# Pacing the two expert dispatches and reordering the work around them in a two-layer mixture-of-experts kernel

## The diff under test

Each dispatch's indirect DMA now waits for the shared expert's progress (`s_hidden`, which starts at 2 and counts the steps that VectorE has done). The last two shared steps (`LATE`) are moved behind the slots on all engines, and the return of the last chunk waits for them in place of the slots. The last two chunks' logits go ahead of the transposes of those chunks, and VectorE copies the last turned even chunk later. The small SiLU for the modulation becomes an exponential on ScalarE behind the first two squares, and add, reciprocal and multiply on VectorE. Six idle matmuls ahead of the return of layer 0 are gone.

```diff
+        LATE = 2
...
             def returned(l):
-                sp.wait_ge(q["s_x"], NCH)
+                sp.wait_ge(q["s_x"], NCH - 1)
...
                 for n in range(NCH):
+                    if n == NCH - 1:
+                        sp.wait_ge(q["s_up"], NCH * MOE[l]["NH"])
...
                 ln(c["ln"], X, c["ready_pe"], lambda k: route(k - 3) if k >= 3 else None, at=LN_AT3)
-                for k in range(NCH - 3, NCH):
-                    route(k)
+                route(NCH - 3)
+                logits(NCH - 2)
+                logits(NCH - 1)
+                turn_rows(NCH - 2)
+                turn_rows(NCH - 1)
...
+                early = NCH * NH - LATE
...
-                for j in range(1, NCH * NH):
+                for j in range(1, early):
                     shared_in(j)
...
-                shared_out(NCH * NH - 1)
+                shared_out(early - 1)
...
-                pe.wait_ge(q["s_x"], NCH)
+                pe.wait_ge(q["s_x"], NCH - 1)
...
@@ behind the slots, TensorE @@
+                for j in range(early, NCH * NH):
+                    shared_in(j)
+                for j in range(early, NCH * NH):
+                    shared_out(j)
...
-            idle(6, 0)
             for k in range(AHEAD):
                 turn_back(0, k)
+            pe.wait_ge(RS[0]["s_x"], NCH)
...
@@ ScalarE @@
-            nc.scalar.activation(sc[:, :, :], cT[:, :, :], ACT.Silu).then_inc(mod_silu, 1)
+            def exp_c():
+                act.wait_ge(ld_c[0], 32)
+                nc.scalar.activation(sc[:, :, :], cT[:, :, :], ACT.Exp, scale=-1.0).then_inc(mod_silu, 1)
...
-            ln(LN_MODA0)
+            ln(LN_MODA0, ahead=exp_c)
...
@@ behind the slots, ScalarE @@
+                for j in range(NCH * NH - LATE, NCH * NH):
+                    shared_silu(j)
...
@@ VectorE @@
+            def silu_c():
+                dve.wait_ge(ld_c[0], 32)
+                dve.wait_ge(mod_silu, 1)
+                nc.vector.tensor_scalar(sc[:, :, :], sc[:, :, :], 1.0, None, ALU.add).then_inc(mod_silu, 1)
+                dve.wait_ge(mod_silu, 2)
+                nc.vector.reciprocal(sc[:, :, :], sc[:, :, :]).then_inc(mod_silu, 1)
+                dve.wait_ge(mod_silu, 3)
+                nc.vector.tensor_tensor(sc[:, :, :], sc[:, :, :], cT[:, :, :], ALU.mult).then_inc(mod_silu, 1)
...
-                keep_rows(NCH - 2)
...
                 link(nc.vector.reduce_max(top, cand, AX_X))
+                keep_rows(NCH - 2)
...
-                shared_next(NCH * NH - todo[0])
-                add_shared(NCH - 1)
+                shared_next(NCH * NH - LATE - todo[0])
+                if added[0] < NCH - 1:
+                    add_shared(NCH - 2)
...
@@ behind the slots, VectorE @@
+                shared_next(LATE)
+                add_shared(NCH - 1)
...
@@ GpSimd, the dispatch @@
                 for n in range(TILES):
+                    pool.wait_ge(q["s_hidden"], n * 7 // 8 + 3 if l else min(n * 2 // 3 + 1, NCH * c["NH"] + 2 - LATE))
                     nc.gpsimd.indirect_dma_start(sorted_rows[l][:, :], bass.IndirectOffsetOnAxis(pos[:, n:n + 1], 0),
                                                  rows[l][:, n, :], None).then_inc(q["dispatched"], 16)
```

More of the change, by code:

```diff
@@ L345, in modulation @@
                 pe.wait_ge(ld_c[l], 32)
-                pe.wait_ge(mod_silu, 1)
+                pe.wait_ge(mod_silu, 4)
                 for m in range(6):
@@ L589, in moe, with logits @@
                 down_f = (down[:, :, :, :] if l == 0 else down).rearrange("p e j d -> p (e j d)")
-                def route(k):
+                def logits(k):
                     pe.wait_ge(ln_out, LNO + 8 * c["ln"] + k + 1)
@@ L598, in route, with turn_rows @@
                         m.then_inc(q["logits"], 1)
+                def turn_rows(k):
                     if k >= 2:
@@ L604, in route @@
                     m.then_inc(q["xt"], 1)
+                def route(k):
+                    logits(k)
+                    turn_rows(k)
                 ln(c["ln"], X, c["ready_pe"], lambda k: route(k - 3) if k >= 3 else None, at=LN_AT3)
-                for k in range(NCH - 3, NCH):
-                    route(k)
+                route(NCH - 3)
[3 more added lines that the diff above has]
+                turn_rows(NCH - 1)
                 def shared_in(j):
@@ L837, in _, with ln @@
                 nc.scalar.sem_inc(RS[l]["s_silu"], 2)
-            act.wait_ge(ld_c[0], 32)
-            nc.scalar.activation(sc[:, :, :], cT[:, :, :], ACT.Silu).then_inc(mod_silu, 1)
-            def ln(call, between=None, at=LN_AT, late=False, first=0, last=NCH):
+            def exp_c():
+                act.wait_ge(ld_c[0], 32)
+                nc.scalar.activation(sc[:, :, :], cT[:, :, :], ACT.Exp, scale=-1.0).then_inc(mod_silu, 1)
+            def ln(call, between=None, at=LN_AT, late=False, first=0, last=NCH, ahead=None):
                 def square(k):
@@ L848, in ln @@
                 square(first + 1)
+                if ahead:
+                    ahead()
                 for k in range(first, last):
@@ L971, in moe, with shared_silu @@
                     nc.scalar.activation(expl, less, ACT.Exp).then_inc(r_exp, 1)
-                for j in range(NCH * NH):
+                def shared_silu(j):
                     act.wait_ge(q["s_gate"], j + 1)
@@ L976, in moe @@
                     nc.scalar.activation(sqb[:, j % 2, :], PS[:, j % 2, :], ACT.Silu).then_inc(q["s_silu"], 1)
+                for j in range(NCH * NH - LATE):
+                    shared_silu(j)
                 def silu(k):
@@ L1128, in ln @@
                 settle_chunk(last - 1)
+            silu_c()
             ln(LN_MODA0, H, mod[:, 0, 1, :], mod[:, 0, 0, :], ahead=lambda k: modulate(0) if k == 1 else None)
@@ L1299, in moe @@
                 keep_rows(NCH - 4)
-                keep_rows(NCH - 2)
                 dve.wait_ge(q["logits"], 1)
                 lgt = PS[:, 6, 0:256].rearrange("p (n e) -> p n e", e=8)
-                todo = [0]
+                todo, added = [0], [0]
                 def shared_next(n):
@@ L1312, in shared_next @@
                                                 ALU.mult).then_inc(q["s_hidden"], 1)
-                        if j and j % NH == 0:
+                        if j // NH > added[0]:
                             add_shared(j // NH - 1)
@@ L1321, in add_shared @@
                     m.then_inc(q["s_x"], 1)
+                    added[0] = t + 1
                 done = [0]
@@ L1429, in moe @@
                         columns[k + 3] = first_column(k + 3)
+                shared_next(LATE)
+                add_shared(NCH - 1)
             def add_routed(l, k):
                 dve.wait_ge(RS[l]["back"], k + 1)
+                if k == NCH - 1:
+                    dve.wait_ge(RS[l]["s_x"], NCH)
                 for b in range(BPC):
```

## What the kernel has to compute

```python
mod = (_silu(L0_c) @ L0_wmod).reshape(L0_c.shape[0], 6, 1, -1)
...
h = _layernorm(x, axis=-1) * (1 + cb) + sb
# layer 0: top-1 of 8 experts, hidden 256, plus a shared expert
logits = x_ @ router.T
onehot = jax.nn.one_hot(jnp.argmax(logits, axis=-1), router.shape[0], dtype=x.dtype)
y = jnp.einsum('bc,be->bc', ye, onehot)     # in effect: each token's own expert
ys = jax.nn.silu(x_ @ w_gate_s.T) * (x_ @ w_up_s.T) @ w_down_s.T
x = x + gb * (y + ys)
# layer 1: the same with hidden 512, the routed part weighted by 2 * the top probability
x = x + gb * (ALPHA * top1_val[..., None] * routed + shared)
```

## Where the time went without the edit

| what | us |
|---|---|
| median of 3 runs | 1077.01 (1076.02 to 1081.6) |
| the profiled execution's own time | 1069.84 |
| its span | 1068.1 |
| TensorE matmul busy | 957.6 (90%) |
| VectorE, ScalarE, GpSimd busy | 638.3, 555.4, 452.2 |
| share of the chain that ended last: TensorE, issue, unknown queue | 76%, 5%, 3% |
| TensorE at L623, idle put down to "issue", over the whole run | 19.8 in 2 pieces |
| ScalarE table load at L862 | starts at 7.71, takes 1.28 |
| first squares of the first layer norm, behind that load | start at 9.01 |

### Profiler output for the unedited kernel

The page is one execution under the profiler, slowest core; times in us unless marked ns, Lnnn a source line. Parts: engine busy times, 40 slices in busy tenths (PEclk is TensorE's granted clock), DMA queues, the critical chain, the costliest instruction groups (busy, mean ns, idle before and its releaser), DMA issues.

```text
span 1068.1 us, 21606 instructions
## 1 busy us (share of the span) xinstructions
PE 957.6 (90%) x7428; PEld 610.4 (57%) x7428; DVE 638.3 (60%) x2100; ACT 555.4 (52%) x1079; POOL 452.2 (42%) x682
## 2 busy tenths in 40 slices
PE   7999999999989989999848998799979958989995
PEld 3566777777643333346316884466646423489994
DVE  3789899998628868726314454777744512344443
ACT  5536676776766455645103554477765201245551
POOL 1146777777517747400742551155530370023331
PEclk9999999999999999999969999999999978999998
DMA  6600000000020000300120243000000011011115
GB/s 213 204 2 3 2 2 3 2 2 3 2 89 0 0 1 0 128 30 1 48 63 23 76 139 88 1 2 2 2 1 1 25 54 33 1 29 46 52 31 170
DMA packets 32602, 42.02 MB, mean 39 GB/s; under 512 B 6960, under 2 KB 26800, under 8 KB 31632
## 3 DMA queue, kind: packets, MB, share of 16 engines
q1 hardware_dynamic: 27952, 31.26, 9.4%
q0 software_dynamic: 4544, 9.38, 2.7%
HBM read 29.16 MB, written 16.66 MB: 43 GB/s over the span
## 4 chain that ended last, share of the span: by engine, by line
PE 76%; DVE 7%; ACT 6%; issue 5%; another core or an unknown queue 3%; DMA 2%; POOL 1%; SPq 0%; DVEq 0%; POOLq 0%; ACTq 0%
PE PS L679 5%; PE PS L431 5%; PE PS L473 4%; PE PS L669 4%; PE PS L662 4%; PE PS L623 4%; PE PS L327 4%; PE PS L336 3%; PE PS L444 3%; PE PS L614 3%; PE PS L616 3%; PE PS L533 2%; PE PS L784 2%; PE PS L424 2%
## 5 line engine op out<-in xcount | busy, mean ns | idle before, releaser
L1609 POOL DMA_INDIRECT token_rows<-xnb,slot_in x78 | 74.6, 956 | 190.7 <-ACT xnb L990 183.4
L890 ACT ACTIVATE pw<-PS 128x384 f32<-128x384 f32 x256 | 111.6, 488 | 71.5 <-PE PS L453 68.8
L1544 POOL TENSOR_SCALAR_AFFINE_SELECT pw<-pw 128x256 f32<-128x256 f32 x256 | 104.6, 432 | 75.6 <-ACT pw L890 73.3
L1148 DVE CUSTOM_DVE_ANT_0 PS<-PS,above 128x256 f32<-128x256 f32 x256 | 115.8, 452 | 23.0 <-PE PS L424 22.8
L1596 POOL TENSOR_TENSOR XS<-XS,N 128x512 f32<-128x512 f32 x64 | 81.1, 1294 | 54.6 <-DVE N L1226 33.8
L431 PE MATMUL PS<-kf,qm 32*128 32x256 f32 x512 | 103.6, 426 | 0.5 <-POOL qm L1553 0.5
L976 ACT ACTIVATE sqb<-PS 128x512 f32<-128x512 f32 x48 | 28.5, 597 | 139.9 <-PE PS L614 87.7
L1400 DVE TENSOR_TENSOR rsb<-sqb,PS 128x256 f32<-128x256 f32 (+1 forms) x78 | 43.3, 555 | 92.6 <-PE PS L669 50.7
L1311 DVE TENSOR_TENSOR rsb<-sqb,PS 128x512 f32<-128x512 f32 x48 | 32.8, 688 | 104.6 <-PE PS L616 49.0
L1566 POOL TENSOR_SCALAR_AFFINE_SELECT pw<-pw 128x256 f32<-128x256 f32 x128 | 55.9, 471 | 69.1 <-ACT pw L1033 69.1
L1150 DVE CUSTOM_DVE_ANT_0 PS<-PS,above 128x128 f32<-128x128 f32 x256 | 84.5, 330 | 0.0
(11 more groups left out here) (211 smaller groups left out, 2377.0 us busy)
## 6 DMA issues: line engine op xcount, KB each, us to landing
sorted_rows<-empty_rows_dram SPq DMA_DIRECT2D x2, 2535.0 KB, 14.6
slot_in<-sorted_rows SPq DMA_DIRECT2D x78, 65.0 KB
N<-token_rows SPq DMA_DIRECT2D x16, 256.0 KB, 5.0
X<-xT_dram SPq DMA_DIRECT2D x8, 256.0 KB, 4.9
ATT<-gate_dram SPq DMA_DIRECT2D x1, 2048.0 KB
XS<-down_dram SPq DMA_DIRECT2D x1, 2048.0 KB
H<-up_dram SPq DMA_DIRECT2D x1, 2048.0 KB
out_dram<-X SPq DMA_DIRECT2D x8, 256.0 KB, 3.0
```

The lines of the kernel that those rows point to most:

```text
L890: nc.scalar.activation(pw[:, w % 2, j + n, :], PS[:, A_PST + (2 * v + n) % 3, 0:3 * P], ACT.Exp).then_inc(a_p, 1)
L1148: nc.vector.tensor_tensor_reduce(x[:, 0:SEQ], x[:, 0:SEQ], above[:, :], 1.0, -3e38, ALU.add, ALU.max, mx[:, t // 8 % 2, 1, j, g:g + 1])
L1544: m = nc.gpsimd.affine_select(x[:, :, SEQ * k:SEQ * k + P], x[:, :, SEQ * k:SEQ * k + P], [[0, 2], [1, P]], ALU.is_ge, 0.0, base=0, channe ...
```

## Timing with the edit

The kernel now needs 4.8% less time.

The changed kernel takes 1025.88 us (1023.17 to 1030.46) against 1079.24 us (1076.02 to 1081.6): a ratio of 0.9519, with a 95% interval of 0.9485 to 0.9554. Ratios in this document are estimated from fast runs alone and can differ by some thousandths from the quotient of the two medians. The profiled spans are 1068.1 and 1022.8 us, 45.3 us apart, and it is these 45.3 us that the traces can place; the kernel before, run 18 times beside the experiments, had a median of 1069.09 us and spread from 1063.31 to 1080.47 us.

A forecast was written before the change was run, and what follows sets the result against it. TensorE was taken to bound the kernel. Savings of 14.7 us (layer 0), 25 (layer 1), some 0.7 a layer (logits) and about 1.5 (start) came near 43, less 3 held back: 1037 us, range 1026 to 1058.

The forecast's parts named there:

- the dense burst of dispatches: Mixture blocks: GpSimd's 32 dispatches, one per 1.26 us, were taken as the cause of stands such as 11.88 us.
- That during the burst all other engines are stopped: Mixture blocks: while GpSimd sends its 32 dispatches, all other engines stand for stretches such as 11.88 us, releaser unnamed.
- That the sends of results in the slots, one per 1.74 us, stop nobody: Slots: 39 sends of the same size, one per 1.74 us, stop nobody; a pace of 1.71 or 2.9 us should cure.
- a rest of the stalls: Both layers: 3 us kept back from the summed saving for remaining stalls, above all in layer 0's burst of nine dispatches.
- The pace in layer 1: Layer 1 dispatches: one per 2.9 us, following the shared steps, and ending before the steps end at about 912 us.
- Layer 0, 14.7 us: Layer 0, shared expert to slots: the first slot starts near 560 us, not 574.7, saving 14.7 us.
- Layer 1, 25 us: Layer 1, shared expert to slots: 30 steps end about 912, first slot starts near 915, not 939.9, saving 25 us.
- The moved steps are free behind the slots: Behind the slots: two late steps, 5.2 us in each layer, fall where TensorE had only idle matmuls, costing about nothing.
- The earlier start and logits, 2.9 us in all: Start and routing: earlier logits save some 0.7 us a layer, the dropped table load and earlier squares about 1.5 us.

The follow-up runs named there:

- run 18: Not a run's label: the unchanged kernel before was run 18 times beside the experiments, median 1069.09 us, spread 1063.31 to 1080.47 us.

## Review

### Why the forecast was right, and where its sizes were off

The main cause was named rightly: the dense burst of dispatches. GpSimd sent 32 indirect DMAs in a row, one per 1.26 us, and after about 14 of them the signals by which TensorE tells ScalarE and VectorE that a product is done came late. In layer 1 of the kernel before, the thirteenth gate product ended at 862.61 us and ScalarE, free since 863.26, took it up at 874.60; the fourteenth ended at 869.99 and was taken up at 886.52. With the paced dispatches the same step takes 0.04 us. TensorE then stood, since it could not go on before the two others had: it was busy for 10.42 of the 25 us from 862 to 887. Tying the DMAs to the progress of the shared expert (61.2 us from the first to the last in layer 1, 2.0 us apart on average) removed all such delays in layer 1 and all above 1.3 us in layer 0. With the waits alone on the old order the span fell by 36.6 of the 45.3 us; with the new order and no waits it fell by 14.2 us (1068.1 to 1053.9). The two overlap. By time, the waits alone gave a ratio of 0.9725, the order alone 0.9875, both 0.9519.

Point by point, against a forecast of 1037 us, 40 us less than 1077:

- That during the burst all other engines are stopped: held in effect only. ScalarE's and VectorE's signals were never more than 0.01 us late; they stood because TensorE's signals had not come.
- That the sends of results in the slots, one per 1.74 us, stop nobody, and that a pace like it would therefore be harmless: the conclusion held, the premise only roughly. No wait on an unknown releaser is left in the shared steps. But in the slots of layer 0 TensorE's signals are up to 1.1 us late (in those of layer 1, with one send per 2.8 us, at most 0.02 us), and no run took this apart. The forecast kept 3 us back for a rest of the stalls, above all for the nine dispatches of layer 0 that are released together. This reserve was not needed: by then TensorE had only its last down products to do, and the engines waited for the rows.
- The pace in layer 1, forecast as 2.9 us a dispatch, was reckoned the wrong way round: eight dispatches go with seven steps, 2.25 us each, and with the first ones let through at once the mean is 61.2 / 31 = 2.0 us. The last one starts at 887.4, ahead of the end of the steps. That "the dispatches end before" came true, but not by the forecast's own figure: 31 x 2.9 = 90 us behind the start at 841.5 would be 931, after the 912 at which it had the steps end. In layer 0 the mean is 43.9 / 31 = 1.4 us, not 1.71.
- Layer 0, 14.7 us: it gained 16.0 us. The forecast also had the reason for what bounds the slots now: they wait for the last dispatches, 13.5 us on TensorE. The two moved steps do next to nothing for the slots' start there; with the pacing alone it came 49.6 us after the first dispatch, with both 48.2 us.
- Layer 1, 25 us: it gained 29.9 us, and this is the largest term that was mis-sized. The forecast counted the steps to the end of the last down product and put the hand-over of 3.1 us behind it. As the new order leaves the last chunk's sum open, VectorE goes over to the slots right behind the last step's product, while TensorE still runs the two down products (1.7 us). And the late signals had cost 23.2 us, not 20: the 32nd down product could have ended at 913.6 and ended at 936.8. 23.2 + 2 x 2.57 + 1.7 = 30.0 us. The pacing's part was measured by itself: 22.9 us. Of the 23.2 us, some 3 are TensorE's clock: behind the last stand, at a granted clock of 0.50 in 888 to 893 us (the lower of the two levels, after TensorE had stood idle), the step from the down product at 887.89 to the next at 893.38 took 5.5 us in place of 2.57.
- The moved steps are free behind the slots: held in layer 1, where the time from the first slot to the end is 129.6 us before and 129.5 us after. From the first slot of layer 0 to the first down product of layer 1 the kernel lost 1.2 us. The moved steps and the dropped idle matmuls are not needed for it: with the waits alone, where neither was changed, the stretch takes 262.0 us (261.0 before, 262.2 in the changed kernel). In the traces the loss lies in the slots. From the first turn to the last result's scaling they take 72.0 us (70.3 before), and TensorE, which had stood for 13.5 us ahead of them, begins them at the lower clock: 0.60 granted in 557 to 562 us, where the kernel before had 1.00 in its first 5 us of slots.
- The earlier start and logits, 2.9 us in all: this step failed. The first scores of attention did come 3.2 us earlier (40.2 for 43.4 us), and the router's first product of layer 0 still 1.6 us earlier (484.4 for 486.0), but the first dispatch only 0.5 us (508.8 for 509.3). Between them the granted clock was lower at times: 0.97 in 277 to 327 us, where the stretch before, 280 to 330 us, had 1.00. Ahead of the dispatch, the counts that VectorE needs came later: it waits 1.68 us for them (0.56 before), as two chunks' turns in place of one now stand between the last logits and the counts on TensorE, and the clock there was 0.91 and 0.87 in place of 1.00. Nor do the other runs show a gain: with the old start and order and the waits alone the first dispatch came at 507.8 us, with the new start and order and no waits at 510.5 us.

The forecast fell 11 us short, 1037 against 1025.88 us. Its terms came to 42.6 us and were cut to 40; the traces have 45.3 us (1.3 more in layer 0, 4.9 more in layer 1, 2.4 less at the start and the routing, 1.2 lost between the layers). That the sum is closer than its terms is luck, as errors of both signs offset each other. The other 8 us of the 53.4 between the medians lie in the spread of the runs, which no trace places; against the later 18 runs of the kernel before, with their median of 1069.09 us, the gain is 43.2 us.

That TensorE's signals are late, and not GpSimd or the work of ScalarE and VectorE, is what the traces show; why they are late stays open. The ends of matmuls in a profile are modelled, so the trace can't tell a late signal from a product that itself completes late. Four candidates are out, as far as these runs go. The Trainium skill ("SBUF — State Buffer", section "SBUF: two separate sides") says that VectorE's two-port modes can lock GpSimd out of writing descriptors. Here GpSimd is never held: its dispatches take 954 to 979 ns in layer 1 before and 956 to 983 ns after, at a period of 1.26 us when dense. And the DMAs don't pile up. The Trainium skill ("Perfetto Trace Analysis", section "DMA Instruction — SWDGE (GPSIMD)") says that such a record ends when the descriptors are written, not when the data has moved. The trace agrees: the last dispatch's record in layer 0 ends at 553.65, and the load that waits for all of them is issued at 555.04. That landing takes 1.4 us, and in the dense kernel the same gap is 1.3 us (549.6 to 550.97), so no queue of data stands behind a dense burst. Rows of 512 in place of 520 bytes changed nothing either. Nor did the engines wait for their instructions to be loaded: in 856 to 900 us of the kernel before, which holds the long stands and their ends, the DMA view has packets of the dispatches and of the slots' loads and none of the two instruction queues. Whether the rate of descriptors, of completion signals or of something else fills up was not tried.

### What to carry to other kernels

When several engines stand for 5 to 12 us with releasers that a profile calls unknown or "issue", look at what a third engine is sending at that time, and measure the gap between the end of the producer and the start of the consumer, engine by engine. Pair them by counting the instructions from the start of the loop: the producer that ended last before the consumer need not be the one that it waited for. If the handoffs from one engine are late and those from the others are not, that engine's signals are. Here a burst of more than some 14 small indirect DMAs, one per 1.26 us, did it, and the remedy was to tie each DMA to the progress of the work that it disturbs; bursts of 8 behind a pause did no harm in layer 1 either. Then look at what bounds the next stage: in layer 0 it is now the last dispatch, with TensorE idle for 13.5 us, and steps moved behind the slots gain nothing for it.

### What was not expected of the hardware

- Only TensorE's signals are delayed, by up to 16 us; ScalarE's and VectorE's, in the same microseconds, by 0.01 us at most.
- The delay is not there at the start of a burst. The first late signal came 17 us after it (dispatches from 831.80, ScalarE late at 848.94); the two bursts of 8 behind a pause had none, 32 in a row cost 21.7 us in layer 1.
- GpSimd's own pace shows nothing of it: 0.96 us a dispatch with or without late signals.
- A head start of 3.2 us at the first stage was 0.5 us by 509 us. Lower granted clocks in new places and one changed order on TensorE lie between; how much each took was not measured.
